# Masked adjacency times normalised rows: three wide row groups, summed halves, and a sign pass on GpSimd

## The chip, the cores and the metric

The kernel runs on one core of one Trainium2 chip. The metric is device time in microseconds, the median of three runs. The engines are called as the profile does: PE (matmul), DVE (VectorE), ACT (ScalarE), POOL (GpSimd), and SP, which only issues transfers.

## The reference

N = 5000 nodes, F = 128 features, 16 classes. `adj` is 5000 x 5000 in float32 with values 0 and 1 here, `y` is one-hot.

```
h   = relu(layernorm(x))                    # per row
m   = adj * (y @ y.T)                       # keep edges inside a class
l1  = max(sum(abs(m), axis=1), 1e-12)
out = x + 0.9 * (m / l1) @ h + 0.1 * h0
```

## The kernel before

Because `y` is one-hot, `y @ y.T` is 1 where two nodes have the same label. The kernel turns `y` into a label per node: `label_col` (one per partition, by block of 128 source nodes) and `label_row` (all 5000 labels, copied into every partition, bfloat16, in SBUF). `adj` arrives transposed, so that a block of 128 source nodes lies on the partitions and the output rows run along the columns. There are 39 whole blocks of source nodes and a remainder of 8 nodes, whose masked rows `m_rem` are made once.

The 5000 output rows are worked in five groups of 1024 (the last 904). For each group all 39 blocks pass through a ring `a_ring` of 13 slots, loaded by SP (L193) in chunks of 3 or 4 blocks, four chunks to a turn of the ring.

- DVE makes the mask of each block in one operation (L519): is the row's label equal to the column's, times `adj`, into `m_ring` in bfloat16, 13 slots too.
- PE multiplies (L354): for each block and each of the group's 8 sub-blocks of 128 rows one matmul with the mask as weights and 257 columns of `h_sb`: 128 of the high half of h, 128 of the low half (h is split into two float16 numbers), and one column of ones that gives the row's sum. Each sub-block has a PSUM bank of its own; the remainder is added by L368.
- ACT checks the input: a pass over the low 16 bits of every number (L309), to see that bfloat16 holds it, and a pass of relu(-a) (L299), to see that none is negative. For 5 of the 12 chunks of a group the sign pass is left out; there DVE copies the masks with the sign cleared (L502, `make_abs`), and PE sums these with matmuls of one column (L361). A slot is free for SP when both the masks and the checks of its chunk are done (L190, L191).
- At a group's end (`finish_group`, called after the first chunk of the next group) DVE makes the base x + 0.1 h0 (L478), the reciprocals of the sums (L481, L484), then per sub-block base + high half (L489) and that + low half (L493). POOL issues the store of the group (L256), SP that of the last one.

Before the first group DVE finds the labels and checks `y` (L419 to L428), takes mean and variance of x (L436), and, after the first chunk of masks, scale and shift per row (`find_affine`, L449 to L454). ACT then makes h in float32 in four parts (L282), between its first checks, and DVE splits each part in two float16 numbers (L462, L463). POOL clears a few tiles at the start (L240 to L246) and places `m_rem` (L251). At the very end all checks are summed to a flag; where one fails, a slow general path runs (`general_path`), which these inputs do not enter.

Of the kernel before, what the change touches and what calls it, by code (L numbers as in the profile page):

```python
# [6 lines left out]
def build_masked_adjacency(nc, x, adj_t, h0, y, y_t, out, *, N):  # L7

# [23 lines left out]
    BANKS = 8  # L32
    HALF = BANKS // 2
    GW = BANKS * P
    NG = B // BANKS
    LW = N - (NG - 1) * GW
    ROUND = [3, 4, 3, 3]
    RB = sum(ROUND)
    START = [sum(ROUND[:q]) for q in range(len(ROUND))]
    Q = len(ROUND)  # L40
    ROUNDS = NB // RB
    CHUNKS = Q * ROUNDS
    WITH_ABS = (1, 3, 5, 7, 9)
    W = 2 * F + 1
    SCALE = 2048.0
    ALPHA, EPS_L1, EPS_LN = 0.1, 1e-12, 1e-5
    PART = 10
    RELU_AT, SPLIT_AT = (0, 1, 3, 5), (1, 2, 4, 6)
    LAB_N = 500
    RK = 500  # L50
    RC = REM * N // RK
    CHECKS = 2 * CHUNKS - len(WITH_ABS)
    BADS = NG * CHECKS + 5

    with ExitStack() as ctx:
# [9 lines left out]
        h0_sb = sb("h0_sb", [P, B, F], F32)  # L65
        h_full = sb("h_full", [P, 2, PART, F], F32)
        h_sb = sb("h_sb", [P, B, W], F16)
        label_row = sb("label_row", [P, N], BF16)
        m_abs = sb("m_abs", [P, max(ROUND), GW], BF16)
        part_sb = sb("part_sb", [P, BANKS, F], F32)  # L70
        out_sb = sb("out_sb", [P, BANKS, F], F32)
        junk = [sb(f"junk{n}", [P, max(ROUND) * GW], U8) for n in range(2)]
# [4 lines left out]
        rem_m = sb("rem_m", [RC, RK], BF16)  # L77
        y_sb = sb("y_sb", [P, B, C], F32)
# [17 lines left out]
        recip = sb("recip", [P, BANKS], F32)  # L96
        l1 = sb("l1", [P, BANKS], F32)
        ps = ctx.enter_context(nc.psum_tensor("ps", [P, BANKS, 512], F32))

        g_adj, g_m, g_abs, g_h, g_rows = (a_ring[:, s, 0:P] for s in range(5))  # L100
        g_yi, g_yj = a_ring[0:C, 5, 0:P], a_ring[0:C, 6, 0:P]

        y_tmp = h_full[:, 0, 0:B * C // F, :].rearrange("p b f -> p (b f)").rearrange("p (b c) -> p b c", c=C)

        yt_sb = m_ring[0:C, :, :].rearrange("c s i -> c (s i)")[:, 0:2 * N]

        y_loaded, yt_loaded, h0_loaded = sem("y_loaded"), sem("yt_loaded"), sem("h0_loaded")
# [3 lines left out]
        a_loaded = [sem(f"a_loaded{q}") for q in range(Q)]  # L111
# [3 lines left out]
        labels_spread, label_row_ready, pool_step = sem("labels_spread"), sem("label_row_ready"), sem("pool_step")  # L115
        var_ready, root_ready, affine_ready = sem("var_ready"), sem("root_ready"), sem("affine_ready")
        relu_ready, h_ready = sem("relu_ready"), sem("h_ready")
        rem_masked, masked, abs_ready, abs_used = sem("rem_masked"), sem("masked"), sem("abs_ready"), sem("abs_used")
        checked, m_used, rows_ready = sem("checked"), sem("m_used"), sem("rows_ready")
        out_stored, tail_stored = sem("out_stored"), [sem(f"tail_stored{n}") for n in range(2)]  # L120
        dve_step, bad_cleared = sem("dve_step"), sem("bad_cleared")
        base_ready, l1_ready, recip_ready = sem("base_ready"), sem("l1_ready"), sem("recip_ready")
        hi_added = sem("hi_added")
# [3 lines left out]
        g_l1_ready, g_recip_ready, g_base_ready = sem("g_l1_ready"), sem("g_recip_ready"), sem("g_base_ready")  # L127
# [4 lines left out]
        def checks_before(c):  # L132

            return 2 * c - sum(k < c for k in WITH_ABS)

        def value(eng, v):

            return v if isinstance(v, int) else eng.snap(eng.to_reg(v))

        def wait(eng, semaphore, v):  # L140

            if not isinstance(v, int) or v > 0:
                eng.wait_ge(semaphore, v)  # L143

        def groups(eng, body):

            body(0, GW)
            with eng.Fori(1, NG - 1) as g:
                body(g, GW)
            body(NG - 1, LW)  # L150

        def ring_chunks(g):

            return [(r * Q + q, r, q, slice(START[q], START[q] + ROUND[q])) for r in range(ROUNDS) for q in range(Q)]

        def steps_of_block(eng, b, body):

            body(b * B, NB, REM)
            with eng.Fori(0, NB - 1) as t:
                body(b * B + t + 1, t, P)  # L160
            body(b * B + NB, NB - 1, P)

        def blocks(eng, body):

            with eng.Fori(0, NB) as b:
                body(b, P)
            body(NB, REM)

        def if_needed(eng, path):

            eng.wait_ge(flag_ready, 1)
            found = eng.value_load(flag[0:1, 0:1], min_val=0, max_val=1)
            with eng.If(found > 0):
                path()

        @block.sync
        def _(sp):
# [5 lines left out]
            def load_group(g, w):  # L183
                for c, r, q, blocks in ring_chunks(g):
                    masked_before = value(sp, g * NB + (r - 1) * RB + blocks.stop)

                    through = checks_before(c - Q + 1) if r else checks_before(c - Q + 1 + CHUNKS) - CHECKS
                    checked_before = value(sp, g * CHECKS + through)
                    if r or not (isinstance(g, int) and g == 0):
                        sp.wait_ge(masked, masked_before)  # L190
                        sp.wait_ge(checked, checked_before)  # L191
                    j = (r * RB + blocks.start) * P
                    sp.dma_start(a_ring[:, blocks, 0:w],  # L193
                                 adj_t[j:j + ROUND[q] * P, bass.ds(g * GW, w)].rearrange("(b p) i -> p b i", p=P),
                                 ).then_inc(a_loaded[q], 16)
# [6 lines left out]
            groups(sp, load_group)


            for n in range(2):
                sp.wait_ge(rows_ready, (NG - 1) * BANKS + (n + 1) * HALF)
                sp.dma_start(out[:, B - BANKS + n * HALF:B - BANKS + (n + 1) * HALF, :],
                             out_sb[:, n * HALF:(n + 1) * HALF, :]).then_inc(tail_stored[n], 16)
            for n in range(2):
                sp.wait_ge(tail_stored[n], 16)  # L210

            def general_path():
                sp.wait_ge(out_stored, 16 * (NG - 1))
# [22 lines left out]
        def _(pool):  # L236

# [6 lines left out]
            nc.gpsimd.memset(h_sb[:, :, 2 * F:W], 1.0).then_inc(ones_ready, 1)  # L244
# [4 lines left out]
            pool.wait_ge(m_rem_cleared, 1)  # L249
            pool.wait_ge(rem_masked, 1)  # L250
            pool.dma_start(m_rem[0:REM, :].rearrange("r (s k) -> r s k", k=RK), rem_m[:, :]).then_inc(rem_placed, 16)  # L251


            with pool.Fori(0, NG - 1) as g:
                pool.wait_ge(rows_ready, (g + 1) * BANKS)
                pool.dma_start(out[:, bass.ds(g * BANKS, BANKS), :], out_sb[:, :, :]).then_inc(out_stored, 16)  # L256
            pool.wait_ge(out_stored, 16 * (NG - 1))

        @block.scalar
        def _(act):  # L260

            for k in range(N // LAB_N):
                act.wait_ge(labels_spread, k + 1)
                nc.scalar.activation(label_row[:, k * LAB_N:(k + 1) * LAB_N], ps[:, k % BANKS, 0:LAB_N],  # L264
                                     ACT.Copy).then_inc(label_row_ready, 1)


            act.wait_ge(label_row_ready, N // LAB_N)
            act.dma_start(rem_labels[:, :], label_row[0:REM, :].rearrange("r (s k) -> r s k", k=RK),
# [5 lines left out]

            def relu_part(n):

                act.wait_ge(affine_ready, 1)
                wait(act, h_ready, n - 1)
# [6 lines left out]
            def junk_writer(k):  # L286


                return k - 1 if k >= 2 else -((CHECKS - 1 - k) % 2)

            act.wait_ge(bad_cleared, 1)
            act.wait_ge(var_ready, 1)
            nc.scalar.activation(root[:, :], var[:, :], ACT.Sqrt).then_inc(root_ready, 1)  # L293

            def check_signs(g, w, k, blocks):
                wait(act, checked, g * CHECKS + junk_writer(k))
                nc.scalar.activation(junk[k % 2][:, 0:(blocks.stop - blocks.start) * w].rearrange("p (b i) -> p b i", i=w),  # L299
                                     a_ring[:, blocks, 0:w], ACT.Relu, scale=-1.0,  # L300
                                     accum_out=bad[:, bass.ds(g * CHECKS + k, 1)]).then_inc(checked, 1)
# [305 lines left out]
```

## Time and profile before

| | us |
|---|---|
| median of three runs | 330.49 (330.31 to 330.51) |
| span of the profiled execution, first to last instruction | 328.7 |
| around that span, up to the median of the runs | 1.8 |
| DVE busy in the span | 306.7 |
| ACT busy | 293.8 |
| PE busy | 235.6 |
| POOL busy | 8.6 |

The profile was taken in one execution of its own; the time listed for it is its span, and what lies around the span is taken as the difference to the median. The chip's table of lines names a group of equal instructions by line, engine and operation, with out<-in and the shape, then its busy time, the mean of one in ns, and the idle time of the engine ahead of it. Consecutive instructions of an engine overlap a little, so the busy time of a group can be less than its count times its mean.

### The profile page before, as it was taken

The numbers are of one execution on the slowest core, as the hardware profiler recorded it, in microseconds if no ns is written. First come the engines' busy times: TensorE is split into PE (matmuls) and PEld (weight loads), VectorE is DVE, ScalarE is ACT, GpSimd is POOL, SyncE is SP. The second block draws the span as 40 slices with busy tenths as digits, with TensorE's granted clock in tenths as the row PEclk, the third lists the DMA queues.
The fourth block names the chain that finished last, engine by engine and source line by source line (L and its number), as shares of the span: only waits on it lengthen the run. The fifth ranks groups of instructions, "written<-read, shape, count | busy, mean of one in ns | idle before, by whom it ended". The sixth has DMA issues, their size and how long they took to land.

```text
span 328.7 us, 6189 instructions
## 1 busy us (share of the span) xinstructions
PE 235.6 (72%) x2332; PEld 175.9 (54%) x2332; DVE 306.7 (93%) x389; ACT 293.8 (89%) x247; POOL 8.6 (3%) x30
## 2 busy tenths in 40 slices
PE   1400996496929878792987877299787739999990
PEld 0100794364718656571875656187565616666660
DVE  4979989889999999999999999999999999999916
ACT  2579999999999999999999999999999998779910
POOL 6000000000000000000000000000000000000000
PEclk9999999989769999976999999589999958999997
DMA  7999965999989999999899999969999987998001
GB/s 185 409 374 346 396 245 180 431 409 408 410 307 373 412 359 399 404 391 335 299 400 349 385 373 398 403 253 411 350 386 370 368 334 265 346 366 352 4 2 64
DMA packets 28017, 108.91 MB, mean 331 GB/s; under 512 B 1312, under 2 KB 1472, under 8 KB 27856
## 3 DMA queue, kind: packets, MB, share of 16 engines
q1 hardware_dynamic: 27200, 106.42, 85.5%
q0 software_dynamic: 624, 2.18, 1.7%
q8 instruction: 11, 0.18, 0.2%
q10 hardware_dynamic: 176, 0.08, 0.1%
q14 instruction: 6, 0.05, 0.0%
HBM read 105.89 MB, written 2.62 MB: 330 GB/s over the span
## 4 chain that ended last, share of the span: by engine, by line
DVE 41%; PE 22%; DMA 18%; issue 11%; ACT 6%; DVEq 1%; SPq 0%; ACTq 0%
DVE m_ring L519 27%; PE ps L354 19%; DMA a_ring<-adj_t 16%; DVE m_abs L502 4%; ACT h_full L282 3%; PE ps L361 3%; DVE part_sb L489 3%; DVE out_sb L493 3%; DVE stats L436 2%; DMA x_sb<-x 2%; ACT junk L309 2%; DVE part_sb L478 1%; ACT junk L299 1%; DVEq L143 1%; PE ps L368 0%
## 5 line engine op out<-in xcount | busy, mean ns | idle before, releaser
L354 PE MATMUL ps<-h_sb,m_ring 128*128 128x257 f16 (+2 forms) x1560 | 206.8, 287 | 62.1 <-DVE out_sb L493 29.2
L519 DVE SCALAR_TENSOR_TENSOR m_ring<-label_row,label_col,a_ring 128x1024 bf16<-128x1024 f32 (+2 forms) x195 | 231.3, 1253 | 2.9 <-DMA a_ring<-adj_t 2.9
L354 PEld LDWEIGHTS ps<-h_sb,m_ring 128*128 128x128 bf16 (+1 forms) x1560 | 149.6, 102 | 113.0 <-issue 53.5
L309 ACT ACTIVATE junk<-a_ring 128x3072 uint8<-128x3072 uint16 (+3 forms) x60 | 174.0, 2900 | 7.4 <-DMA a_ring<-adj_t 6.8
L299 ACT ACTIVATE junk<-a_ring 128x3072 uint8<-128x3072 f32 (+1 forms) x35 | 94.1, 2687 | 0.0
L361 PE MATMUL ps<-h_sb,m_abs 128*128 128x1 f16 x720 | 24.2, 164 | 16.3 <-DVE m_abs L502 16.3
L361 PEld LDWEIGHTS ps<-h_sb,m_abs 128*128 128x128 bf16 x720 | 21.9, 95 | 21.7 <-DVE m_abs L502 20.5
L502 DVE TENSOR_SCALAR m_abs<-m_ring 128x4096 uint16<-128x4096 uint16 (+3 forms) x25 | 27.7, 1109 | 0.0
L282 ACT ACTIVATE h_full<-x_sb,shift,rstd 128x128 f32<-128x128 f32 x40 | 15.8, 478 | 1.0 <-DVE shift L454 1.0
L489 DVE SCALAR_TENSOR_TENSOR part_sb<-ps,recip,part_sb 128x128 f32<-128x128 f32 x40 | 10.8, 343 | 0.5
L309 ACT ACTIVATION_READ_ACCUMULATOR junk<-a_ring (+1 forms) x60 | 11.2, 187 | 0.0
L493 DVE SCALAR_TENSOR_TENSOR out_sb<-ps,recip,part_sb 128x128 f32<-128x128 f32 x40 | 10.8, 342 | 0.0
L264 ACT ACTIVATE label_row<-ps 128x500 bf16<-128x500 f32 x10 | 4.9, 630 | 5.6 <-PE ps L335 5.6
L335 PE MATMUL ps<-m_ring,class_w 16*128 16x500 bf16 x10 | 4.3, 613 | 7.2 <-DMA m_ring<-y_t 7.2
L436 DVE BATCH_NORM_STATS2 stats<-x_sb 128x6 f32<-128x128 f32 x40 | 7.8, 276 | 0.3 <-DMA x_sb<-x 0.3
L256 POOL DMA_DIRECT2D result<-out_sb x4 | 2.1, 538 | 228.8 <-DVE out_sb L493 228.8
L481 DVE TENSOR_SCALAR l<-ps 128x8 f32<-128x8 f32 x5 | 0.8, 160 | 7.3 <-PE ps L354 7.3
L299 ACT ACTIVATION_READ_ACCUMULATOR junk<-a_ring (+1 forms) x35 | 6.5, 187 | 0.0
L335 PEld LDWEIGHTS ps<-m_ring,class_w 16*128 16x128 bf16 x10 | 1.3, 134 | 9.4 <-DMA m_ring<-y_t 7.2
L463 DVE TENSOR_TENSOR h_sb<-h_full,h_sb 128x1280 f16<-128x1280 f32 x4 | 6.0, 1495 | 0.1
L478 DVE SCALAR_TENSOR_TENSOR part_sb<-h_sb,x_sb 128x1024 f32 (+1 forms) x5 | 6.1, 1219 | 0.0
L293 ACT ACT_TABLE_LOAD x1 | 1.3, 1283 | 5.2 <-DVE var L442 5.2
(49 smaller groups left out, 33.0 us busy)
## 6 DMA issues: line engine op xcount, KB each, us to landing
a_ring<-adj_t SPq DMA_DIRECT2D x36, 1536.0 KB, 9.0
a_ring<-adj_t SPq DMA_DIRECT2D x12, 2048.0 KB, 9.9
a_ring<-adj_t SPq DMA_DIRECT2D x9, 1356.0 KB, 8.3
a_ring<-adj_t SPq DMA_DIRECT2D x3, 1808.0 KB, 8.3
x_sb<-x SPq DMA_DIRECT2D x4, 640.0 KB, 8.5
h_sb<-h SPq DMA_DIRECT2D x1, 2560.0 KB, 13.4
result<-out_sb POOLq DMA_DIRECT2D x4, 512.0 KB, 6.1
result<-out_sb SPq DMA_DIRECT2D x2, 256.0 KB, 2.0
```

The source lines that it names most:

```text
L282: made = nc.scalar.activation(h_full[:, n % 2, b, :], x_sb[:, c, :], ACT.Relu, bias=shift[:, c:c + 1], scale=rstd[:, c:c + 1])
L299: nc.scalar.activation(junk[k % 2][:, 0:(blocks.stop - blocks.start) * w].rearrange("p (b i) -> p b i", i=w), a_ring[:, blocks, 0:w], ACT. ...
L309: nc.scalar.activation(junk[k % 2][:, 0:nb * w].rearrange("p (b i) -> p b i", b=nb), a_ring[:, :, :].bitcast(U16)[:, blocks, 0:2 * w:2], A ...
L354: mm = nc.tensor.matmul(ps[0:m, k, 0:width], m_ring[:, s, k * P:k * P + m], h_sb[:, b, 0:width], start=(b == 0), stop=(b == NB - 1))
L361: mm = nc.tensor.matmul(ps[0:m, k, W - 1:W], m_abs[:, s, k * P:k * P + m], h_sb[:, 0, W - 1:W], start=False, stop=False)
L436: st = nc.vector.bn_stats(stats[:, b, :], x_sb[:, b, :])
L463: nc.vector.tensor_tensor(h_sb[:, bs, F:2 * F], full, h_sb[:, bs, 0:F], ALU.subtract).then_inc(h_ready, 1)
L478: nc.vector.scalar_tensor_tensor(part_sb[:, :, :], h0_sb[:, bs, :], ALPHA, x_sb[:, bs, :], ALU.mult, ALU.add).then_inc(base_ready, 1)
L489: nc.vector.scalar_tensor_tensor(part_sb[:, k, :], ps[:, k, 0:F], recip[:, k:k + 1], part_sb[:, k, :], ALU.mult, ALU.add).then_inc(hi_adde ...
L493: nc.vector.scalar_tensor_tensor(out_sb[:, k, :], ps[:, k, F:2 * F], recip[:, k:k + 1], part_sb[:, k, :], ALU.mult, ALU.add).then_inc(rows ...
L502: nc.vector.tensor_scalar(m_abs[:, 0:blocks.stop - blocks.start, 0:w].bitcast(U16), m_ring[:, blocks, 0:w].bitcast(U16), 0x7FFF, None, ALU ...
L519: nc.vector.scalar_tensor_tensor(m_ring[:, s, 0:w], labels, label_col[:, b:b + 1], a_ring[:, s, 0:w], ALU.is_equal, ALU.mult).then_inc(mas ...
```

## The change

- The output rows are worked in three groups of 1920, 1920 and 1160 rows (15, 15 and 10 sub-blocks). The ring has 5 slots of two blocks each, a chunk is two blocks (the last has one), and there are 20 chunks to a group. All loops are written out.
- h_sb keeps high half, ones column, a free column, low half. PE does two matmuls per block and sub-block: 129 columns (high half and ones), then 128 columns (low half) into the same 128 PSUM columns. Three sub-blocks share a PSUM bank. DVE then makes one pass per sub-block from PSUM.
- `make_abs` and `m_abs` are gone. The low-bits pass stays on ACT for every chunk. The sign pass is on ACT for the first six chunks of the first group and for chunks 4, 9, 14 and 19 of each group. For all others POOL writes min(a, 0), bounded below, in bfloat16 to `neg` (two buffers); PE adds these with one-column matmuls into column 400 of bank 0.
- The split of h (eight parts of 5 blocks) and the base (0.1 h0 added into x, eight parts) are on POOL. h0 is loaded in parts into the two buffers `h_full`.
- `m_ring` has four slots, of one block each. The labels lie in SBUF (`labels`) as before.
- The check of `y` on DVE runs after chunk 2 of the first group. ACT runs one square root at the start. All stores are issued by SP. `adj_t` is padded to 5120 columns in memory, and the remainder's rows come as an input of their own.

The core of the diff:

```diff
-    BANKS = 8
-    GW = BANKS * P
-    ROUND = [3, 4, 3, 3]
-    WITH_ABS = (1, 3, 5, 7, 9)
-    W = 2 * F + 1
+    PER_BANK = 3
+    GROUP = [15, 15, 10]
+    WIDTH = [min(N, (FIRST[g] + GROUP[g]) * P) - FIRST[g] * P for g in range(NG)]
+    GW = max(WIDTH)
+    W1 = F + 1
+    LO = F + 2
+    SIGN_COL = 400
+    CHUNKS = (NB + 1) // 2
+    SLOTS = 5
+    MR = 4
+    PART = 5
+    RELU_AT = (0, 0, 0, 0, 1, 1, 2, 2)
...
+    def sign_on_act(g, c):
+        return (g == 0 and c < 6) or c % 5 == 4
...
-        a_ring = sb("a_ring", [P, RB, GW], F32)
-        m_ring = sb("m_ring", [P, RB, GW], BF16)
+        a_ring = sb("a_ring", [P, SLOTS, 2, GW], F32)
+        m_ring = sb("m_ring", [P, MR, GW], BF16)
+        neg = sb("neg", [P, 2, 2, GW], BF16)
...
+            def load_h0(n):
+                sp.wait_ge(h_ready, B // PART)
+                if n >= 2:
+                    sp.wait_ge(base_ready, n - 1)
+                bs = slice(n * PART, (n + 1) * PART)
+                sp.dma_start(h_full[:, n % 2, :, :], h0[:, bs, :]).then_inc(h0_loaded[n % 2], 16)
+
+            for g, c in every:
+                q = place[g, c]
+                slot, bs, w = q % SLOTS, blocks_of(c), WIDTH[g]
+                if q >= SLOTS:
+                    sp.wait_ge(masked, masked_by(q - SLOTS + 1))
+                    sp.wait_ge(checked, checks_by(q - SLOTS + 1))
+                    if signs_by(q - SLOTS + 1):
+                        sp.wait_ge(neg_made, signs_by(q - SLOTS + 1))
...
+                if g == 0 and c in range(11, 11 + B // PART):
+                    load_h0(c - 11)
+                if g > 0 and c == 6:
+                    store_group(g - 1)
...
+            def split_part(n):
...
+                pool.wait_ge(relu_ready, n + 1)
+                nc.gpsimd.tensor_copy(h_sb[:, bs, 0:F], full).then_inc(pool_step, 1)
+                pool.wait_ge(pool_step, n + 2)
+                nc.gpsimd.tensor_tensor(h_sb[:, bs, LO:W], full, h_sb[:, bs, 0:F], ALU.subtract).then_inc(h_ready, 1)
+
+            def base_part(n):
...
+                pool.wait_ge(h0_loaded[n % 2], 16 * (n // 2 + 1))
+                nc.gpsimd.tensor_scalar(part, part, ALPHA, 0.0, ALU.mult, ALU.add).then_inc(pool_step, 1)
+                pool.wait_ge(pool_step, B // PART + n + 2)
+                nc.gpsimd.tensor_tensor(x_sb[:, bs, :], x_sb[:, bs, :], part, ALU.add).then_inc(base_ready, 1)
...
+            def find_negatives(g, c):
...
+                pool.wait_ge(a_loaded[q % SLOTS], 16 * (q // SLOTS + 1))
+                if n >= 2:
+                    pool.wait_ge(neg_used, n - 1)
+                nc.gpsimd.tensor_scalar(neg[:, n % 2, 0:nb, 0:w], a_ring[:, q % SLOTS, 0:nb, 0:w], 0.0, -BIG,
+                                        ALU.min, ALU.max).then_inc(neg_made, 1)
+
+            for n in range(B // PART):
+                split_part(n)
+            for g, c in every:
+                if not sign_on_act(g, c):
+                    find_negatives(g, c)
+                if g == 0 and c == 6:
+                    place_remainder()
+                if g == 0 and c in range(12, 12 + B // PART):
+                    base_part(c - 12)
...
+            for g, c in every:
+                check_low_bits(g, c)
+                if g == 0:
+                    for n in range(B // PART):
+                        if RELU_AT[n] == c:
+                            relu_part(n)
+                if sign_on_act(g, c):
+                    check_signs(g, c)
...
-                            mm = nc.tensor.matmul(ps[0:m, k, 0:width], m_ring[:, s, k * P:k * P + m],
-                                                  h_sb[:, b, 0:width], start=(b == 0), stop=(b == NB - 1))
+                    m = m_ring[:, at % MR, k * P:(k + 1) * P]
+                    nc.tensor.matmul(acc(k, 0, W1), m, h_sb[:, b, 0:W1], start=(b == 0 and k % PER_BANK == 0),
+                                     stop=False, skip_group_check=True)
+                    mm = nc.tensor.matmul(acc(k, 0, F), m, h_sb[:, b, LO:W], start=False, stop=(b == NB - 1),
+                                          skip_group_check=True)
...
+            def sum_negatives(g, c):
+                n = signs_by(place[g, c])
+                pe.wait_ge(neg_made, n + 1)
+                for s in range(len(blocks_of(c))):
+                    for k in range(GROUP[g]):
+                        mm = nc.tensor.matmul(ps[:, 0, SIGN_COL:SIGN_COL + 1], neg[:, n % 2, s, k * P:(k + 1) * P],
+                                              h_sb[:, 0, F:W1], start=False, stop=False, skip_group_check=True)
+                mm.then_inc(neg_used, 1)
+
+            for g in range(NG):
+                for c in range(CHUNKS):
+                    for b in blocks_of(c):
+                        sum_block(g, b)
+                    if c == CHUNKS - 3:
+                        sum_remainder(g)
+                    if c > 0 and not sign_on_act(g, c - 1):
+                        sum_negatives(g, c - 1)
...
+            def mask_block(g, b):
+                q = place[g, b // 2]
+                at = g * NB + b
+                if at >= MR:
+                    dve.wait_ge(m_used, at - MR + 1)
+                nc.vector.scalar_tensor_tensor(m_ring[:, at % MR, 0:WIDTH[g]], label_row[g], label_col[:, b:b + 1],
+                                               a_ring[:, q % SLOTS, b % 2, 0:WIDTH[g]], ALU.is_equal,
+                                               ALU.mult).then_inc(masked, 1)
...
+                for k in range(GROUP[g]):
+                    nc.vector.scalar_tensor_tensor(out_sb[:, k, :], acc(k, 0, F), recip[:, k:k + 1],
+                                                   x_sb[:, FIRST[g] + k, :], ALU.mult, ALU.add).then_inc(rows_ready, 1)
```

## Rows read from the trace of the kernel before

**Rows 1.** The page, busy time, share of the span and instructions of each engine.

```profile
PE 235.6 (72%) x2332; PEld 175.9 (54%) x2332; DVE 306.7 (93%) x389; ACT 293.8 (89%) x247; POOL 8.6 (3%) x30
```

**Rows 2.** The page, the chain that ended last: shares of the span by line.

```profile
DVE m_ring L519 27%; PE ps L354 19%; DMA a_ring<-adj_t 16%; DVE m_abs L502 4%; ACT h_full L282 3%; PE ps L361 3%; DVE part_sb L489 3%; DVE out_sb L493 3%; DVE stats L436 2%; DMA x_sb<-x 2%; ACT junk L309 2%; DVE part_sb L478 1%; ACT junk L299 1%; DVEq L143 1%; PE ps L368 0%
```

**Rows 3.** Stretches: us, busy PE, PEld, DVE, ACT, POOL, granted clock, DMA share, GB/s.

```profile
62.00:92.00 30.00, 21.22 (x198) 15.81 (x195) 28.50 (x26) 29.88 (x22) 0.00 (x0) 0.89 1.02 411
92.00:148.00 56.00, 44.93 (x464) 34.86 (x464) 55.91 (x61) 55.88 (x39) 0.56 (x1) 0.91 0.99 377
...
263.00:321.00 58.00, 51.89 (x464) 33.99 (x464) 50.58 (x63) 45.56 (x39) 0.53 (x1) 0.91 0.63 236
```

**Rows 4.** Waits of SP's queue: us in total, times, longest.

```profile
SPq L191 <- ACT junk L299: 111.9, 26, 20.6
```

**Rows 5.** The page, costliest groups: busy us, mean ns, idle before.

```profile
L502 DVE TENSOR_SCALAR m_abs<-m_ring 128x4096 uint16<-128x4096 uint16 (+3 forms) x25 | 27.7, 1109 | 0.0
...
L489 DVE SCALAR_TENSOR_TENSOR part_sb<-ps,recip,part_sb 128x128 f32<-128x128 f32 x40 | 10.8, 343 | 0.5
...
L463 DVE TENSOR_TENSOR h_sb<-h_full,h_sb 128x1280 f16<-128x1280 f32 x4 | 6.0, 1495 | 0.1
L478 DVE SCALAR_TENSOR_TENSOR part_sb<-h_sb,x_sb 128x1024 f32 (+1 forms) x5 | 6.1, 1219 | 0.0
```

**Rows 6.** Groups by line with shapes apart, masks, one-column matmuls, cast, short clears.

```profile
L519 DVE SCALAR_TENSOR_TENSOR m_ring<-label_row,label_col,a_ring 128x1024 bf16<-128x1024 f32 x117 | 141.5, 1277 | 0.0
...
L519 DVE SCALAR_TENSOR_TENSOR m_ring<-label_row,label_col,a_ring 128x904 bf16<-128x904 bf16 x39 | 42.3, 1155 | 0.0
L361 PE MATMUL ps<-h_sb,m_abs 128*128 128x1 f16 x702 | 23.3, 164 | 16.3 <-DVE m_abs L502 16.3
...
L462 DVE CAST h_sb<-h_full 128x1280 f16<-128x1280 f32 x4 | 3.3, 828 | 2.8 <-ACT h_full L282 2.8
...
L242 POOL MEMSET class_row<- 128x1 f32 x16 | 0.6, 88 | 0.0
```

**Rows 7.** Timeline of the start, POOL and a DVE pass: start, us, instruction.

```profile
1.15 0.28 POOL L240 CAST class_w<-class_col 16x128 bf16<-16x128 int32 x1
...
1.98 0.30 POOL L245 MEMSET ones<- 128x128 f32 x1
2.23 4.26 POOL L246 MEMSET m_rem<- 128x5000 bf16 x1
...
4.83 0.83 DVE L419 TENSOR_TENSOR h_full<-y_sb,class_row 128x640 f32<-128x640 f32 x1 [3.72 <-DMA y_sb<-y]
```

**Rows 8.** Timeline of DVE around the first masks: start, us, instruction.

```profile
17.96 3.67 DVE L519 SCALAR_TENSOR_TENSOR m_ring<-label_row,label_col,a_ring 128x1024 bf16<-128x1024 bf16 x3
...
22.90 0.20 DVE L454 SCALAR_TENSOR_TENSOR shift<-mean,rstd 128x40 f32<-128x40 f32 x1
```

**Rows 9.** The page, bytes from memory, and transfers: KB each, us to landing.

```profile
HBM read 105.89 MB, written 2.62 MB: 330 GB/s over the span
...
a_ring<-adj_t SPq DMA_DIRECT2D x36, 1536.0 KB, 9.0
...
result<-out_sb POOLq DMA_DIRECT2D x4, 512.0 KB, 6.1
result<-out_sb SPq DMA_DIRECT2D x2, 256.0 KB, 2.0
```

**Rows 10.** The chain in order of time, a stretch of matmuls: start, us.

```profile
244.27 0.75 PE ps L361 x24
245.02 2.71 PE ps L354 x24
```

**Rows 11.** Groups by line with shapes apart, ACT.

```profile
L309 ACT ACTIVATE junk<-a_ring 128x3072 uint8<-128x3072 uint16 x36 | 99.0, 2751 | 2.0 <-DMA a_ring<-adj_t 1.5
...
L309 ACT ACTIVATE junk<-a_ring 128x4096 uint8<-128x4096 uint16 x12 | 43.3, 3605 | 0.0
...
L282 ACT ACTIVATE h_full<-x_sb,shift,rstd 128x128 f32<-128x128 f32 x40 | 15.8, 478 | 1.0 <-DVE shift L454 1.0
```

More of the change, by code:

```diff
@@ L126, in build_masked_adjacency, with acc @@
         g_yy_ready, g_m_step, g_m_ready = sem("g_yy_ready"), sem("g_m_step"), sem("g_m_ready")
-        g_l1_ready, g_recip_ready, g_base_ready = sem("g_l1_ready"), sem("g_recip_ready"), sem("g_base_ready")
+        g_l1_ready, g_recip_ready = sem("g_l1_ready"), sem("g_recip_ready")
         g_rows_ready, g_stored = sem("g_rows_ready"), sem("g_stored")
         block = ctx.enter_context(nc.Block())
[L132 to L154, printed above, removed]
+        label_tiles = [(g, i, min(LAB_N, WIDTH[g] - i)) for g in range(NG) for i in range(0, WIDTH[g], LAB_N)]
+        tiles_through = [sum(t[0] <= g for t in label_tiles) for g in range(NG)]
+        def acc(k, n, width):
+            return ps[:, k // PER_BANK, (k % PER_BANK) * W1 + n:(k % PER_BANK) * W1 + n + width]
         def steps_of_block(eng, b, body):
@@ L202, in _, with store_group @@
[L202 to L210, printed above, removed]
+            def store_group(g):
+                sp.wait_ge(rows_ready, FIRST[g] + GROUP[g])
+                sp.dma_start(out[:, FIRST[g]:FIRST[g] + GROUP[g], :], out_sb[:, 0:GROUP[g], :]).then_inc(out_stored, 16)
@@ L259, in _ @@
+            for g, c in every:
[5 more added lines that the diff above has]
+                    base_part(c - 12)
         @block.scalar
         def _(act):
-            for k in range(N // LAB_N):
+            act.wait_ge(bad_cleared, 1)
+            nc.scalar.activation(root[:, 0:1], bad[:, 0:1], ACT.Sqrt).then_inc(table_ready, 1)
@@ L263, in _ @@
+            for k, (g, i, w) in enumerate(label_tiles):
                 act.wait_ge(labels_spread, k + 1)
[L264 to L269, printed above, removed]
+                i0 = FIRST[g] * P + i
+                nc.scalar.activation(labels[:, i0:i0 + w], ps[:, k % SPREAD_BANKS, 0:w], ACT.Copy,
+                                     ).then_inc(label_row_ready, 1)
@@ L284, in relu_part @@
                 made.then_inc(relu_ready, 1)
[L286 to L301, printed above, removed]
@@ new lines, in sum_remainder @@
+            def sum_remainder(g):
+                if g == 0:
+                    pe.wait_ge(rem_placed, 16)
+                for k in range(GROUP[g]):
+                    i = (FIRST[g] + k) * P
+                    m = min(P, N - i)
+                    nc.tensor.matmul(acc(k, 0, W1)[0:m], m_rem[:, i:i + m], h_sb[:, NB, 0:W1], start=False, stop=False,
+                                     skip_group_check=True)
+                    nc.tensor.matmul(acc(k, 0, F)[0:m], m_rem[:, i:i + m], h_sb[:, NB, LO:W], start=False, stop=False,
+                                     skip_group_check=True)
@@ new lines, in _ @@
+            find_variance()
+            for g in range(NG):
+                dve.wait_ge(label_row_ready, tiles_through[g])
+                for c in range(CHUNKS):
+                    q = place[g, c]
+                    dve.wait_ge(a_loaded[q % SLOTS], 16 * (q // SLOTS + 1))
+                    for b in blocks_of(c):
+                        mask_block(g, b)
+                        if g == 0 and b == 0:
+                            find_affine()
+                    if g == 0 and c == 2:
+                        check_one_hot()
+                    if g == 0 and c == 4:
+                        mask_remainder()
+                    if g > 0 and c == 0:
+                        finish_sums(g - 1)
+                        finish_rows(g - 1)
```

359 lines of the change are left out of this document (158 added, 201 removed).

## The prediction

> **What bounds the kernel now.** I read the busy shares first [rows 1]: DVE is busy 93% of a 328.7 us span, ACT 89%, PE 72%, POOL 3%. Then the chain of waits [rows 2]: its largest piece is the mask pass on DVE (L519), then matmuls and the loads of the ring. An average hides stages, so next a table by stretch [rows 3]. In a middle group (92 to 148 us) DVE works 55.9 of 56 us and ACT 55.9, while the loads still move 377 GB/s; once (62 to 92 us) they move 411 GB/s. Three resources are thus nearly full together, DVE and ACT first, the loads 10% behind, and POOL stands idle. In the last group (263 to 321 us) PE is longest with 51.9 of 58 us and the loads are half idle. The load queue mostly waits for ACT to release ring slots [rows 4]. So a change gains only if it shortens DVE and ACT together, and can gain until the loads bind.
>
> **Taken from DVE.** The copies that cleared the mask's sign (27.7 us), half of the two PSUM passes (10.8), the base (6.1) and the split's second step (6.0) [rows 5], and the split's cast (3.3) [rows 6]: 53.9 us.
>
> **The masks.** A pass over 1024 columns holds DVE 141.5/117 = 1.209 us, one over 904 columns 42.3/39 = 1.085 [rows 6]: 1.033 ns per column and 0.151 us beside. 1920 columns then cost 2.13 us and 1160 cost 1.35, and the three groups 39 x (2.13 + 2.13 + 1.35) = 219.1 us, against 231.3 now. The labels already lie in SBUF, so reading them is no change. DVE's total falls to about 241 us.
>
> **Put on POOL.** 43 sign passes: eleven of 2 x 1920 columns in the first group, sixteen in the second, sixteen of 2 x 1160 in the third, 140,800 columns in all. Then, in eight parts of 640 columns each, the split (a cast, a subtraction) and the base (a scaling, an addition): 32 instructions. The trace has no such pass on POOL, so I bound it. The nearest long one is the clearing of m_rem, 5000 columns in 4.26 us; with the 128 columns of L245 in 0.30 us that is 0.81 ns per column and 0.20 us beside [rows 7]. The one short cast, 128 columns in 0.28 us, gives at most 1.49 ns per column if only the 0.088 us of a one-column clear is taken off [rows 6, 7]. Sign passes: 43 x 0.20 + 140.8 x 0.81 = 123 us, or 214 at 1.49. Split and base, taking two reads' worth for a two-tensor step: 16 x (0.72 + 1.24) = 31 us, or 48. POOL's sum is 154 us, at most 262. I take 154, since the long row is nearest in length. If POOL works beside DVE, all of this is hidden: a chunk needs 3.3 us of POOL and 4.27 of DVE.
>
> **Whether it may work beside DVE** is what the case hangs on. The cast of one SBUF tensor takes 0.83 us for 1280 columns [rows 6], the subtraction of two 1.50 us [rows 5]: with one tensor DVE goes twice as fast. I read this as two ways into SBUF, both taken by an operation with two SBUF tensors, as every mask pass is. POOL must read a_ring as well. No row shows POOL reading while such an operation runs. One shows it writing: L419 (two SBUF tensors, 640 columns, 0.83 us) ran at the masks' rate (640 x 1.033 + 151 = 812 ns) inside the clearing of m_rem [rows 7]. So writing shared no way; reading is open. The price runs from 0 (POOL has a way of its own) to the whole 154 us (it uses DVE's second one and they take turns). I take turns as likelier, since a third stream at full rate is nowhere seen.
>
> The Trainium skill decides this more sharply than the rows: SBUF — State Buffer, "Who interferes with whom", says that a VectorE instruction with two SBUF inputs contends with a GpSimd instruction that reads SBUF, that a writing one does not, and that the later of the two waits for the earlier to end. The writing half agrees with L419's 0.83 us; no run here shows the reading half. By it the sum is the one with turns, without it the first rival's.
>
> **The sum, with turns.** First mask at 18.0 us [rows 8]; masks 219.1; between them on DVE the affine step (21.6 to 23.1 us [rows 8], 1.5), the one-hot check that moves behind chunk 2 (about 2.0, four small passes like L419), the remainder's mask 0.7 and two short sums and reciprocals 1.0. The row passes of the first two groups read only one SBUF tensor, so they lie beside POOL's next sign pass and cost nothing; without that cover, 8 us. POOL 154. Each change of turn breaks the overlap of two DVE passes, 1.277 - 1.209 = 0.068 us, 75 times: 5.1. Tail: the last block's 20 matmuls and 20 sign matmuls 1.8, sums and verdict 1.0, ten row passes of 0.27 (10.8/40) 2.7, one 640 KB store between 2.0 us (256 KB from SP) and 6.1 (512 KB from POOL) [rows 9], say 4, and 0.5 of signals: 10. Sum 411.4 us. In the first group ACT does the sign passes of six chunks beside eight relu parts, now behind POOL's split, and releases chunk 5's slot about when DVE and POOL come to chunk 10: I add 6 for the meeting, with 0 and 15 as ends. The span comes to 417; 330.5 - 328.7 = 1.8 us lie around it, 419, given as 420 us.
>
> **Steps that cost nothing then.** PE: two matmuls of 129 and 128 columns take the place of one of 257, which takes 2.71/24 = 0.113 us; a one-column matmul takes 0.031 [rows 10]. The halves cost 0.057 each by share of columns, 0.072 on the line between the two rows. A chunk is 60 halves and 30 sign matmuls, 4.3 to 5.3 us, under 7.7 us of DVE and POOL. Without that cover the loads' 4.8 us (1.97 MB at 411 GB/s) are as long. ACT: 3.39 us for a low-bits pass of 3840 columns (2.75 at 3072 plus 0.834 ns per column more [rows 11]) per chunk, or 6.8 for the few with both. Four mask buffers: PE uses one in 1.7 us, DVE fills one in 2.13, so they bind only where PE waits, once per group. SP's queue: the loads of h0 from part 2 on wait for POOL's base two parts before, and every later ring load stands behind them, so for six chunks only two are on the way (9 us to land [rows 9]); that needs 6 to 7 us per chunk, hidden under 7.7, but 10 us in all without turns.
>
> **Rivals.**
> *POOL has a way of its own* (faster). Then the loads bind: 105.9 MB [rows 9] at 411 GB/s are 257 us from 1.5 us on; ACT's first six chunks (12 x 3.39 + 16 us of relu, from 18 us) hold chunk 10's load to 74 us instead of 57, 17 us; h0's queueing 10; last mask and tail 12. 298 + 1.8 = 300 us. For it: the idle POOL and the unharmed L419. Against it: that row only writes. It decides from one fifth down: 330.5 - 300 = 30 us is a fifth of POOL's 154, so if less than that shows on DVE, the change wins.
> *Turns, and a slow POOL*: at 1.49 ns per column, 420 + 108 = 528 us. For it: the short cast; against it: the long clear.
> *Turns for part of a pass only*: between a fifth and nine tenths of POOL's time, 335 to 400 us.
> *The sign matmuls queue on their one column.* Before, neighbours went to eight banks; now all add to column 400 of bank 0. If each waits for the one before, 0.164 us [rows 6] in place of 0.031, PE needs 3200 x 0.057 + 1130 x 0.164 = 368 us, about 405 with start and tail even without turns. It decides above 0.047 us each (30 of them beside 3.4 us in the loads' 4.8). Against it: blocks of sums in one place are what accumulating does anyway.
>
> The Trainium skill on the slow POOL: GPSIMD Engine Reference, "Engine selection", calls one-input passes there roughly line-rate and two-input ones about twice slower than VectorE. No run here shows either; by it the price stays at the lower end, as taken.
>
> **How the numbers follow.** Turns at POOL's low price 0.58; turns with a slow POOL 0.17; POOL beside DVE 0.15; turns in part 0.06; the one column 0.04. "Same" is within 0.2%, 0.7 us, about what a measurement of this kernel can tell: only the partial case can land there, 0.01. Faster 0.15, slower 0.84. The range 345 to 505 takes in the likeliest with its own ends (400 to 450), nearly all of the partial case and of the one column, and three quarters of the slow POOL; outside stay POOL beside DVE and the slowest POOL, 0.2.
>
> **What would show it.** Turns: the mean of a 1920-column mask pass, or the idle time ahead of it with no releaser, grows well over 2.2 us, or POOL's sign pass over 3.3 us takes 5 and more, the loads fall below 300 GB/s, and POOL's and DVE's times in a middle stretch add up to it. If masks stay at 2.2 us, sign passes near 3.3 and the loads near 400 GB/s, the prediction is wrong at its root. Sign passes of about 5.7 us beside undisturbed masks would be a slow POOL alone. PE longest with one-column matmuls over 0.047 us apart would be the column.

## The result, and the profile after

The changed kernel takes 413.75 us (median of four runs, 412.78 to 419.8) beside 330.5 us for the kernel before on the same chip: a ratio of 1.2513, interval 1.2488 to 1.2538. The 419.8 us is a slow run, which the ratio leaves out. The profiled execution has a span of 410.8 us.

The page: busy time of each engine, the chain by engine, and the bytes.

```profile
PE 265.0 (65%) x4346; PEld 253.0 (62%) x4346; DVE 340.8 (83%) x233; ACT 249.8 (61%) x212; POOL 264.5 (64%) x101
...
HBM read 105.89 MB, written 2.62 MB: 264 GB/s over the span
...
DVE 27%; POOL 23%; PE 20%; DMA 12%; issue 10%; ACT 5%; SPq 2%; DVEq 0%; POOLq 0%; ACTq 0%
```

No engine is full any more. DVE runs 233 instructions where it ran 389 [rows 1], and yet is busy 34 us longer; POOL went from 8.6 us to 264.5; the same bytes flow at 264 GB/s where they flowed at 330 [rows 9]. An engine with fewer instructions and more busy time has single instructions that grew. The groups with their shapes apart (busy us, mean ns, idle before and its releaser) show which, and whether their width alone explains it:

```profile
L505 DVE SCALAR_TENSOR_TENSOR m_ring<-labels,label_col,a_ring 128x1920 bf16<-128x1920 bf16 x78 | 237.3, 3103 | 50.7 <-DMA a_ring<-adj_t 41.6 <-PE ps L380 9.1
L505 DVE SCALAR_TENSOR_TENSOR m_ring<-labels,label_col,a_ring 128x1160 bf16<-128x1160 bf16 x39 | 75.6, 2012 | 5.0 <-PE ps L380 5.0
...
L274 POOL TENSOR_SCALAR neg<-a_ring 128x3840 bf16<-128x3840 f32 x27 | 136.9, 5081 | 77.5 <-PE ps L400 61.5 <-DMA a_ring<-adj_t 16.0
L274 POOL TENSOR_SCALAR neg<-a_ring 128x2320 bf16<-128x2320 f32 x16 | 52.6, 3293 | 33.2 <-PE ps L400 32.9
...
L400 PE MATMUL ps<-h_sb,neg 128*128 128x1 f16 x1130 | 34.7, 164 | 15.5 <-POOL neg L274 15.5
...
L531 DVE SCALAR_TENSOR_TENSOR out_sb<-ps,recip,x_sb 128x128 f32<-128x128 f32 x40 | 10.6, 343 | 0.1
```

The mask pass, 1.28 us on 1024 columns before [rows 6], takes 3.10 us on 1920 and 2.01 on 1160, where width alone would give 2.13 and 1.35; the row pass, with one tensor in SBUF and one in PSUM, takes the same 343 ns as before [rows 5]. The median of all masks lies well under these means (2214 ns between 1412 and 5444), so some passes are free and others take more than twice as long. The timeline shows free ones and held ones in the same group. On DVE (start us, us, instruction and count, idle before):

```profile
192.69 21.37 DVE L505 SCALAR_TENSOR_TENSOR m_ring<-labels,label_col,a_ring 128x1920 bf16<-128x1920 bf16 x10
221.45 98.85 DVE L505 SCALAR_TENSOR_TENSOR m_ring<-labels,label_col,a_ring 128x1920 bf16<-128x1920 bf16 x29 [7.39 <-PE ps L380]
...
324.71 13.46 DVE L505 SCALAR_TENSOR_TENSOR m_ring<-labels,label_col,a_ring 128x1160 bf16<-128x1160 bf16 x10
```

and on POOL in the same time:

```profile
199.84 29.43 POOL L274 TENSOR_SCALAR neg<-a_ring 128x3840 bf16<-128x3840 f32 x4 [8.25 <-PE ps L400]
235.63 15.79 POOL L274 TENSOR_SCALAR neg<-a_ring 128x3840 bf16<-128x3840 f32 x3 [6.36 <-PE ps L400]
256.24 4.69 POOL L274 TENSOR_SCALAR neg<-a_ring 128x3840 bf16<-128x3840 f32 x1 [4.82 <-PE ps L400]
270.16 15.05 POOL L274 TENSOR_SCALAR neg<-a_ring 128x3840 bf16<-128x3840 f32 x3 [9.23 <-PE ps L400]
290.06 4.67 POOL L274 TENSOR_SCALAR neg<-a_ring 128x3840 bf16<-128x3840 f32 x1 [4.84 <-PE ps L400]
302.53 3.85 POOL L274 TENSOR_SCALAR neg<-a_ring 128x3840 bf16<-128x3840 f32 x1 [7.80 <-PE ps L400]
308.38 9.36 POOL L274 TENSOR_SCALAR neg<-a_ring 128x3840 bf16<-128x3840 f32 x2 [2.01 <-PE ps L400]
```

Ten masks in 21.37 us are 2.137 each, and ten of the third group 1.346 each: the undisturbed durations. The 29 masks from 221.45 on would then need 62.0 us and took 98.85, so 36.9 us were lost in them. In that stretch POOL finished thirteen sign passes: the last two of the first four (the earlier of them had begun at 220.62, 0.8 us before the stretch), then 3 + 1 + 3 + 1 + 1 + 2. One that met an idle DVE took 3.38:

```profile
66.74 3.38 POOL L274 TENSOR_SCALAR neg<-a_ring 128x3840 bf16<-128x3840 f32 x1
```

Thirteen of these, less the 0.8 us, are 43.1 us, so the masks lost 36.9 us to 43.1 us of POOL's own work, more than four fifths: the two engines hardly worked side by side, they took turns. Over the whole run the masks were busy 312.8 us where 78 x 2.137 + 39 x 1.346 = 219.2 would do: 93.6 us held. The second loss is idle time of DVE before masks, 55.7 us by the two groups: 41.6 for loads, all in the first group, and 14.1 for PE. Of the latter, 12.4 us (7.39 and 5.02, early in the second and third groups) go back to the turns too: there PE itself had waited 9.9 and 5.6 us for a sign pass that was held behind a row of ten masks.

### The profile page after: what moved, and what is told of

Read it like the earlier page. It is cut to its first block, busy times and chain, and to the rows that moved or that the text cites. A ratio compares the mean times of both kernels' runs of the same rounds, so it can differ in the third digit from the quotient of the medians.

```text
span 410.8 us, 9611 instructions
## 1 busy us (share of the span) xinstructions
PE 265.0 (65%) x4346; PEld 253.0 (62%) x4346; DVE 340.8 (83%) x233; ACT 249.8 (61%) x212; POOL 264.5 (64%) x101
## 3 DMA queue, kind: packets, MB, share of 16 engines
HBM read 105.89 MB, written 2.62 MB: 264 GB/s over the span
## 4 chain that ended last, share of the span: by engine, by line
DVE 27%; POOL 23%; PE 20%; DMA 12%; issue 10%; ACT 5%; SPq 2%; DVEq 0%; POOLq 0%; ACTq 0%
DVE m_ring L505 25%; DMA a_ring<-adj_t 12%; POOL neg L274 11%; PE ps L378 9%; PE ps L380 9%; POOL h_sb L253 4%; POOL h_sb L251 3%; POOL x_sb L261 3%; ACT junk L326 3%; PE ps L400 2%; POOL h_full L259 2%; ACT h_full L316 1%; DVE out_sb L531 1%; ACT junk L335 1%; SPq L178 1%
## 5 line engine op out<-in xcount | busy, mean ns | idle before, releaser
L505 DVE SCALAR_TENSOR_TENSOR m_ring<-labels,label_col,a_ring 128x1920 bf16<-128x1920 bf16 (+1 forms) x117 | 312.8, 2740 | 55.8 <-DMA a_ring<-adj_t 41.6
L378 PE MATMUL ps<-h_sb,m_ring 128*128 128x129 f16 x1560 | 225.1, 242 | 114.3 <-DVE m_ring L505 85.8
L274 POOL TENSOR_SCALAR neg<-a_ring 128x3840 bf16<-128x3840 f32 (+1 forms) x43 | 189.5, 4416 | 110.7 <-PE ps L400 94.4
L326 ACT ACTIVATE junk<-a_ring 128x3840 uint8<-128x3840 uint16 (+3 forms) x60 | 174.3, 2905 | 120.5 <-DMA a_ring<-adj_t 120.5
L378 PEld LDWEIGHTS ps<-h_sb,m_ring 128*128 128x128 bf16 x1560 | 170.3, 110 | 123.3 <-DVE m_ring L505 83.3
L380 PE MATMUL ps<-h_sb,m_ring 128*128 128x128 f16 x1560 | 225.1, 243 | 0.0
L380 PEld LDWEIGHTS ps<-h_sb,m_ring 128*128 128x128 bf16 x1560 | 170.0, 109 | 0.0
L335 ACT ACTIVATE junk<-a_ring 128x3840 uint8<-128x3840 f32 (+3 forms) x17 | 48.3, 2844 | 0.0
L400 PE MATMUL ps<-h_sb,neg 128*128 128x1 f16 x1130 | 34.7, 164 | 15.5 <-POOL neg L274 15.5
L400 PEld LDWEIGHTS ps<-h_sb,neg 128*128 128x128 bf16 x1130 | 33.3, 97 | 16.0 <-POOL neg L274 15.8
L253 POOL TENSOR_TENSOR h_sb<-h_full,h_sb 128x640 f16<-128x640 f32 x8 | 22.7, 2839 | 0.6
(56 smaller groups left out, 41.6 us busy)
```

The costliest lines, as they stand in the source:

```text
L253: nc.gpsimd.tensor_tensor(h_sb[:, bs, LO:W], full, h_sb[:, bs, 0:F], ALU.subtract).then_inc(h_ready, 1)
L274: nc.gpsimd.tensor_scalar(neg[:, n % 2, 0:nb, 0:w], a_ring[:, q % SLOTS, 0:nb, 0:w], 0.0, -BIG, ALU.min, ALU.max).then_inc(neg_made, 1)
L326: nc.scalar.activation(junk[k % 2][:, 0:nb * w].rearrange("p (b i) -> p b i", i=w), a_u16[:, q % SLOTS, 0:nb, 0:2 * w:2], ACT.Copy, accum_ ...
L335: nc.scalar.activation(junk[k % 2][:, 0:nb * w].rearrange("p (b i) -> p b i", i=w), a_ring[:, q % SLOTS, 0:nb, 0:w], ACT.Relu, scale=-1.0, ...
L378: nc.tensor.matmul(acc(k, 0, W1), m, h_sb[:, b, 0:W1], start=(b == 0 and k % PER_BANK == 0), stop=False, skip_group_check=True)
L380: mm = nc.tensor.matmul(acc(k, 0, F), m, h_sb[:, b, LO:W], start=False, stop=(b == NB - 1), skip_group_check=True)
```

## The experiments

The theory: a DVE pass with two tensors in SBUF and a POOL pass that reads SBUF can't run together. Rivals: a POOL pass disturbs whatever it does (a slow or greedy engine); two engines reading the same ring collide; the cost lies in the loads of h0 that now stand in SP's queue.

### POOL only writes

```diff
-  nc.gpsimd.tensor_scalar(neg[...], a_ring[...], 0.0, -BIG, ALU.min, ALU.max)
+  nc.gpsimd.memset(neg[...], 0.0)
```

> POOL's 43 sign passes are replaced by clears of the same tile and size (the sign of those chunks is not looked at): POOL writes as much as before, reads nothing, and every wait stays. Theory (POOL's reads and the mask passes' second SBUF tensor share a way and take turns; writes do not): a 1920-column mask pass falls from 3.1 us in the mean to 2.2 or 2.3, DVE's mask time from 313 us to about 230, the time from 414 to about 320 us (300 to 335; the loads and the first group's holds then set it). Rival (DVE is slowed by anything POOL does, or the time is set by matmuls and load queues): masks stay near 3 us, time 400 to 415.

Measured: 335.94 us in one run (before: 330.74 on that chip), 1 us above the theory's range of 300 to 335. Groups with shapes apart:

```profile
L504 DVE SCALAR_TENSOR_TENSOR m_ring<-labels,label_col,a_ring 128x1920 bf16<-128x1920 bf16 x78 | 175.0, 2291 | 60.3 <-DMA a_ring<-adj_t 58.6 <-PE ps L379 1.6
...
L274 POOL MEMSET neg<- 128x3840 bf16 x27 | 89.0, 3298 | 81.2 <-PE ps L399 48.1 <-DMA a_ring<-adj_t 33.1
```

Just as many POOL passes of about the same length (3.3 us) and the masks are nearly free: 175.0 us against 166.7 undisturbed. Of the 8 us that stay, about 6 lie in nine masks that met a pass of the split or the base, which still read; the others run at 2.2 us each. That POOL is greedy whatever it does falls. What the theory had not counted are the load waits ahead of the masks: 58.6 us, where the changed kernel had 41.6.

### POOL reads another tile

```diff
-  nc.gpsimd.tensor_scalar(neg[...], a_ring[...], 0.0, -BIG, ALU.min, ALU.max)
+  nc.gpsimd.tensor_scalar(neg[...], y_sb[...], 0.0, 0.0, ALU.mult, ALU.add)
```

> POOL's 43 sign passes read as many columns from another SBUF tile (y, times zero) in place of the ring slot that DVE and ACT read, and write the same tile (the sign of those chunks is not looked at). Theory (any read of SBUF by POOL takes turns with a mask pass): nothing changes, 405 to 420 us, 1920-column masks 2.9 to 3.2 us in the mean. Rival (two or three engines collide because they read the same ring slot): as with no reading, about 320 us and masks of 2.2 to 2.3.

The values of `y_sb` are repeated along the columns until the widths agree. Measured: 412.77 us (one run).

```profile
L510 DVE SCALAR_TENSOR_TENSOR m_ring<-labels,label_col,a_ring 128x1920 bf16<-128x1920 bf16 x78 | 242.7, 3174 | 46.0 <-DMA a_ring<-adj_t 44.2 <-PE ps L385 1.7
...
L277 POOL TENSOR_SCALAR neg<-y_sb 128x3840 bf16<-128x3840 f32 x27 | 122.8, 4554 | 91.5 <-PE ps L405 71.9 <-DMA a_ring<-adj_t 19.6
```

The masks are as long as with the ring read. What counts is that POOL reads SBUF at all, not that it reads the same tile; the collision in the ring falls.

### The mask's second input out of SBUF

ACT copies the group's labels into two PSUM banks ahead of each group, as pairs in float32, and the mask reads them there.

```diff
+  nc.scalar.activation(ps[:, 5:7, 0:halves[g] // 2], pairs, ACT.Copy)   # ahead of group g
...
-  label_row = [labels[:, FIRST[g] * P:FIRST[g] * P + WIDTH[g]] for g in range(NG)]
+  label_row = [labels_ps[:, 5:7, 0:halves[g]] for g in range(NG)]
```

> The labels of a group are copied by ACT into two idle PSUM banks at its start, and the mask passes read them there, so that each has one SBUF tensor; POOL's work is unchanged. Theory (the turns come from the mask's second SBUF tensor): masks of 1920 columns 2.1 to 2.4 us, POOL's sign pass 3.4 us in nearly all cases, time about 320 us (300 to 340), faster than before. Rival (POOL's reading slows DVE whatever DVE reads): 405 to 415 us.

Measured: 317.67 us (316.33 to 318.44), ratio to before 0.9599, interval 0.9565 to 0.9633; 96 us less than the changed kernel, close to the 93.6 that were held.

```profile
L518 DVE SCALAR_TENSOR_TENSOR m_ring<-ps,label_col,a_ring 128x1920 bf16<-128x1920 bf16 x78 | 168.8, 2212 | 49.1 <-DMA a_ring<-adj_t 44.8 <-issue 3.7 <-PE ps L393 0.6
...
L277 POOL TENSOR_SCALAR neg<-a_ring 128x3840 bf16<-128x3840 f32 x27 | 91.4, 3387 | 78.2 <-PE ps L413 45.9 <-DMA a_ring<-adj_t 32.2
...
L413 PE MATMUL ps<-h_sb,neg 128*128 128x1 f16 x1130 | 34.3, 163 | 0.0
```

Nothing of POOL's work was taken away, and both sides are free: masks 2.21 us, sign passes 3.39. The waits that hung on the turns are gone with them: PE no longer waits for a sign pass (0.0 us where it was 15.5), and DVE waits 0.6 us for PE where it was 9.1 before these masks. This is the experiment that shows the cause: the change's whole loss, and more, hangs on where one operand of the mask lies. The load waits of the first group are still there (44.8); in the second the loads bind. The stretch of that group (length, busy PE, PEld, DVE, ACT, POOL, granted clock, DMA share, GB/s):

```profile
157.00:248.00 91.00, 84.10 (x1659) 80.99 (x1657) 82.81 (x42) 76.59 (x48) 49.92 (x17) 0.99 1.00 409
```

### The loads of h0 by POOL's queue, with and without turns

```diff
 # SP, in the first group
-  if g == 0 and c in range(11, 11 + B // PART):
-      load_h0(c - 11)
 # POOL
-  if g == 0 and c in range(12, 12 + B // PART):
+  if g == 0 and c in range(10, 10 + B // PART):
+      if c >= 12:
+          base_part(c - 12)
+      load_h0(c - 10)
+  if g == 0 and c in range(18, 20):
       base_part(c - 12)
```

> The eight loads of h0 are issued by POOL, in the order of its own base steps, and no longer stand in SP's queue ahead of ring loads; the turns stay. Theory (mask passes and POOL's passes share the path; the first group's load waits, 42 us of DVE, hide POOL work that then moves onto the path): DVE's load waits fall to 15 to 30 us, the time by 5 to 20 us, to 394 to 409. Rival (the load waits are a cost of their own): the time falls by their part behind the h0 loads, 30 us or more, to 385 or less.

Measured: 410.61 us (409.63 to 410.97), ratio to before 1.24, interval 1.2375 to 1.2425. That is 3.1 us less than the changed kernel; I had expected 5 to 20.

```profile
L507 DVE SCALAR_TENSOR_TENSOR m_ring<-labels,label_col,a_ring 128x1920 bf16<-128x1920 bf16 x78 | 249.0, 3259 | 21.8 <-DMA a_ring<-adj_t 20.0 <-PE ps L382 1.7
L507 DVE SCALAR_TENSOR_TENSOR m_ring<-labels,label_col,a_ring 128x1160 bf16<-128x1160 bf16 x39 | 75.3, 2001 | 5.5 <-PE ps L382 5.5
```

Half of the load waits went (41.6 to 20.0), but the masks' busy time rose from 312.8 to 324.3 us, and DVE's waits for PE from 16.0 to 21.6; 3.5 us of waiting for the base are new. That is what one expects if POOL's work, which had found DVE waiting, now meets a mask: a wait that covers another loss is not worth its own length. The same edit together with the labels in PSUM:

> Labels in PSUM and the h0 loads on POOL's queue together. Theory (without turns the loads bind, and the first group's load waits of 45 us are a cost of their own): with labels in SBUF the same move of the h0 loads gave 3 us, here it gives 12 to 20, 298 to 306 us. Rival (the h0 loads in SP's queue hide behind something else here too): 313 to 318 us.

Measured: 305.06 us (304.57 to 305.89), ratio to before 0.9225, interval 0.9206 to 0.9245. Without turns the same edit is worth 12.6 us (317.67 to 305.06).

### Fewer sign passes on ACT

On top of the last one:

```diff
-  return (g == 0 and c < 6) or c % 5 == 4
+  return (g == 0 and c < 3) or c % 5 == 4
```

> The same, and of the first group's sign passes ACT does chunks 0 to 2 only (and 4, by the rule of every fifth); 3 and 5 go to POOL. Theory (in the first group ring slots wait for ACT): two passes of 3.39 us leave ACT's queue ahead of chunk 10's load, 4 to 7 us less than the run beside it. Rival (POOL, busy with the split until about 55 us, releases these slots no earlier): within 2 us of it.

Measured: 301.12 us (300.47 to 301.97), ratio to before 0.9107, interval 0.9087 to 0.9127: 3.9 us less than without it, just under the 4 to 7 that I expected, and the fastest of all. The stretches of its first two groups (columns as above):

```profile
65.00:140.00 75.00, 60.63 (x1191) 58.14 (x1188) 58.82 (x30) 66.64 (x42) 57.73 (x36) 0.96 1.01 409
140.00:235.00 95.00, 88.42 (x1699) 85.07 (x1699) 89.68 (x69) 80.80 (x54) 58.53 (x19) 0.95 1.00 410
```

Both run at 409 to 410 GB/s, the rate that the kernel before shows in one of its stretches only [rows 3], so the loads bind here, with PE and DVE close behind in the second stretch. The 105.89 MB would take 258 us at 410 GB/s; what is left above it lies at the start, in the third group and in the tail.

### The kernel before, with POOL passes added

To see the price without anything else of the change: in the kernel before, POOL runs 28 passes over 3840 columns, seven behind each of its four stores, once reading x and once only clearing. Nobody uses their result.

```diff
+  nc.gpsimd.tensor_scalar(spare, x_sb[...], 0.0, -3.0e38, ALU.min, ALU.max)   # 28 times
```

> The kernel before, with 28 passes added on idle POOL (seven behind each of four stores): min and max over 3840 columns of x in SBUF into a tile that nobody reads; nothing waits for them. Theory (POOL's reads take turns with DVE's mask passes, whatever tile they read): 28 x 3.38 = 95 us of POOL, nearly all on a DVE that is 97% busy in these groups: 405 to 430 us. Rival (the loss needs something else of the change: wide groups, the ring slot read by three engines, sums in one column): 330 to 335 us.

Measured: 417.15 us (one run; before: 331.11).

```profile
L527 DVE SCALAR_TENSOR_TENSOR m_ring<-label_row,label_col,a_ring 128x1024 bf16<-128x1024 f32 x117 | 197.7, 1757 | 0.0
...
L263 POOL TENSOR_SCALAR h_full<-x_sb 128x3840 bf16<-128x3840 f32 x28 | 137.8, 4920 | 2.1
```

The wide masks grew by 56.2 us (141.5 before, [rows 6]), the 904-column ones by 18.8 (42.3 to 61.1), the copies that clear the sign by 12.7 (27.7 to 40.4): 87.7 us on DVE for 28 x 3.38 = 94.6 us of POOL. An engine whose results nobody uses took 86 us from the kernel. The clears:

```diff
+  nc.gpsimd.memset(spare, 0.0)   # 28 times
```

> The same 28 places, but clears of 3840 columns (3.3 us each), which write and read nothing. Theory: the mask passes do not notice; only the 20 fast one-tensor passes of those groups (the sign-cleared copies, four numbers to the ns) could meet them: 330 to 345 us. Rival (any POOL pass holds DVE): 405 to 430 us.

Measured: 343.71 us (one run).

```profile
L526 DVE SCALAR_TENSOR_TENSOR m_ring<-label_row,label_col,a_ring 128x1024 bf16<-128x1024 f32 x117 | 141.4, 1278 | 0.0
L509 DVE TENSOR_SCALAR m_abs<-m_ring 128x3072 uint16<-128x3072 uint16 x8 | 15.8, 1972 | 0.0
...
L263 POOL MEMSET h_full<- 128x3840 bf16 x28 | 98.6, 3521 | 1.4
```

and the copies in the kernel before:

```profile
L502 DVE TENSOR_SCALAR m_abs<-m_ring 128x3072 uint16<-128x3072 uint16 x8 | 7.6, 952 | 0.0
```

The masks don't notice the clears. The 13 us come from elsewhere: the fast copies, 952 ns each at 3072 columns in the kernel before, take 1972 here, and all of them together 44.8 us for 27.7 [rows 5]. So a fast pass over one tensor does give way to a pass that only writes, and a mask with two does not.

## Why the prediction was right, and where it was not

**Turns.** The mechanism that I put first is the one that acts, and its four signs are all there: masks of 3.10 us, sign passes of 5.08, 264 GB/s, and in the stretch from 221 us on 62.0 us of masks and 43.1 of POOL, which nearly add up to its 98.85 (6% too much). The inference from the fast cast, that DVE has two ways into SBUF and a mask takes both, fits the labels in PSUM (96 us) and the clears; the two ways are a picture, and what the runs show is which passes hold each other.

The Trainium skill, SBUF — State Buffer, "Who interferes with whom", says that a VectorE instruction with two SBUF inputs contends with a GpSimd instruction that reads SBUF but not with one that only writes. The reading half now has its number here, 93.6 us held by 43 sign passes and the split and base, and the writing half a second one (141.4 us for the wide masks under 28 clears). The prediction counted on one thing more, that the later of the two waits for the earlier to end; the measured order is not that simple, as the last section shows.

**The masks and POOL's own price.** 2.13 and 1.35 us were predicted for a free mask; 2.137 and 1.346 were measured, 219.2 us for 219.1. A sign pass was put at 3.31 and 2.08 us by the long clear; alone it takes 3.39 and 2.12 (labels in PSUM). With split and base, 160 us of POOL for the 154 predicted; the two-tensor steps were put low, at 1.24 us each where the subtraction takes 1.36 and the addition 1.54. The slow POOL is out.

**Where the sum was mis-sized.** Two terms missed, in opposite directions. "POOL 154, all on the path", with 5.1 for the changes of turn, came out as 93.6 us held in the masks: where DVE stood idle (about 46 us of POOL's work, an estimate from the two timelines), or ran row passes that read one SBUF tensor (about 4), POOL's work cost nothing. And the idle time before masks, for which the sum had only "6 for the meeting" in the first group (ends 0 and 15), came out as 55.7 us: 41.6 for loads in that group, far outside its ends, and 14.1 for PE, which the sum had at nothing. Together they are 149.3 us for the 165.1 predicted. They are not independent: POOL hid in the very time that DVE stood idle, so what the one term was too high the other was mostly too low, and the total (413.75 us for 420) is closer than its terms deserve; that is in part luck. The rest goes the other way: the first mask came at 19.9 us instead of 18.0, and the row passes of the first two groups, costed at nothing, stood in DVE's line with 4.0 us each. Their cover was there in part: POOL's passes ran beside them for 2.8 and 1.5 us, until 191.6 and 322.3.

**The step under the second miss** is the one on SP's queue: h0's loads were to be "hidden under 7.7" us per chunk with turns, and 10 us without. SP's queue, by its waits (us in total, times, longest):

```profile
SPq L198 <- POOL neg L274: 130.7, 27, 19.4
SPq L196 <- ACT junk L335: 70.1, 6, 26.8
SPq L187 <- POOL x_sb L261: 67.7, 6, 26.4
```

Line 187 is the load of h0, waiting for the base on POOL: six times, 67.7 us, up to 26.4 us in one go, with the ring's loads behind it. I had counted on one base part per chunk of 7.7 us; these waits are 11.3 us each. Why so long was not isolated: each part stands in POOL's line behind sign passes that take turns, and takes turns itself (its addition 2.43 us where 1.54 do alone). Taking the step away removed 21.6 of the 41.6 us of load waits but only 3.1 of the time; without turns it was worth 12.6, near the 10. What made the other 20.0 us of load waits was not separated: ACT's six early sign passes hold ring slots (line 196 above), but their number was changed only in a kernel without turns, where two fewer gave 3.9 us.

**PE.** The sign matmuls don't queue on their one column: 34.7 us for 1130 are 0.031 each, as with eight banks before [rows 10]; that rival falls. The halves were put at 0.057 to 0.072 us. The chain in order of time has them at both of two lengths (start, us, what):

```profile
199.84 17.48 POOL neg L274
217.32 0.05 issue
217.36 0.96 PE ps L400 x30
218.32 0.13 PE ps L378
218.45 0.11 PE ps L380
...
221.17 0.06 PE ps L380
221.23 0.06 PE ps L378
```

0.06 is the size predicted. The 0.11 follow on a POOL pass for which PE stood still, and the granted clock tells the two apart (columns as in the stretches above):

```profile
217.40:221.00 3.60, 3.60 (x57) 3.60 (x58) 0.00 (x0) 0.00 (x0) 3.60 (x2) 0.51 0.70 213
221.10:225.00 3.90, 3.90 (x89) 3.90 (x87) 3.55 (x1) 0.00 (x0) 3.90 (x2) 1.00 1.02 424
```

At 0.51 (the 1.2 GHz level) a half costs twice what it costs at 1.00 (2.4 GHz). With PE late, DVE waited 7.39 us for a mask buffer: the four mask buffers bind where PE waits, as said, but the three waits of this kind (14.1 us) were not in the sum. PE was late here because of the turns: the sign pass that it waited for had been held behind the masks.

**The first rival** (POOL with a way of its own, 300 us) has the wrong mechanism for this kernel. Once the way is made free, the kernel takes 317.67 us, 18 more than that rival's sum, which had h0's queueing (10) and ACT's first chunks (17) in it; with both lowered it takes 305.06 and 301.12. That the last is near 300 is thus no proof of the sum, though the loads do bind in its first two stretches, as the rival had it.

## What to carry to other kernels

Before work moves to an idle POOL, count the tensors in SBUF that DVE's passes read at that time and ask whether POOL's pass reads: two and a read cost most of POOL's time for as long as DVE is busy with such passes, and the remedy here was to put one of DVE's operands into PSUM, not to give up the move. When two losses share a queue or a cover, size them together: removing the smaller one (the load waits) gave 3 us while the larger stood and 13 once it was gone. A long mean with a short median in a group was the sign of turns here; look for the stretch in which the pass runs free, and take the undisturbed price from it.

## What was not expected of the hardware

The turns are not in order of asking. The sign pass at 199.84 lasted 17.48 us, five times its length, while DVE ran on through its row of ten masks at 2.137 us each, undelayed, six of which began after the sign pass; the row ended at 214.06, and POOL's pass 3.26 us later, about its own length. The row of ten at 324.71 held the sign pass at 329.67 in the same way. In the stretch from 221 us on POOL's passes took 3.9 to 5.4 us and masks paid for most of it. What decides which engine goes first was not tried.

A pass over one SBUF tensor on DVE can be held too, and by a pass that only writes, when it runs at the fast rate: 952 to 1972 ns at 3072 columns under the clears.

On POOL the second tensor is what is dear: its addition of two takes 1.54 us for 640 columns alone and its scaling of one 0.73, and the min/max pass from float32 to bf16 over 3840 columns takes 3.38 us, hardly more than a clear of as many (3.30). DVE's own pass over two tensors of 640 columns takes 0.83 [rows 7].
